# A graph stack on one core: the finish of each attention layer, whole or in seven batches of node tiles

### What does this kernel compute?

```
xw    = (h @ W).reshape(n, 6, C)
al_s  = sum(xw * a_src, -1);  al_d = sum(xw * a_dst, -1)
e     = leaky_relu(al_s[src] + al_d[dst], 0.2)
ex    = exp(e - segment_max(e, dst)[dst])
out   = segment_sum(xw[src] * ex / segment_sum(ex, dst)[dst], dst) + bias
```

### Which lines change?

Steps 2 to 6 above, with the stores and the 49 scatters of the following layer, become one block, `stage_relay`. POOL issues the 49 end gathers first, with a semaphore per batch, then the scatters for the next layer batch by batch; `stage_attention` gets a flag `send`, set for layer 1 alone, and without it issues no scatters. The arrays `vals`, `al_d` and `e_self` are kept over the layers and overwritten batch by batch. The masks, the merge, the turned rows, the product and the terms each work on seven tiles; the tails and the products, which DVE copied out before, are copied by ACT (the product of layer 3 by DVE, with the factor 1/6). SP stores each batch's rows when its terms are there.

```diff
-        def stage_attention(al_d, ch, width, val_of, run, tail, tmax, neg):
+        def stage_attention(al_d, ch, width, val_of, run, tail, tmax, neg, send):
...
-                    for k in range(NT):
-                        g.indirect_dma_start(out=starts_h, out_offset=bass.IndirectOffsetOnAxis(ap=start_d[:, k:k + 1], axis=0),
-                                             in_=al_d[:, k, :], in_offset=None).then_inc(c_st.sem, 16)
+                    if send:
+                        for k in range(NT):
...
-        def stage_tails(tail, tmax, n_sums):
+        def stage_relay(layer, run, tail, tmax, vals, al_d, e_self, got, res):
...
+                @block.gpsimd
+                def _(g):
+                    for k in range(NT):
+                        g.indirect_dma_start(out=got[:, k, :], out_offset=None, in_=run,
+                                             in_offset=bass.IndirectOffsetOnAxis(ap=end_d[:, k:k + 1], axis=0)).then_inc(c[k // TB].sem, 16)
+                    if not last:
+                        for it in range(NB):
+                            g.wait_ge(sem("al_for_pool"), 1)
...
+                            for k in range(it * TB, (it + 1) * TB):
+                                g.indirect_dma_start(out=starts_h, out_offset=bass.IndirectOffsetOnAxis(ap=start_d[:, k:k + 1], axis=0),
+                                                     in_=al_d[:, k, :], in_offset=None).then_inc(c_st.sem, 16)
+
+                @block.sync
+                def _(sp):
+                    if not last:
+                        for it in range(NB):
+                            sp.wait_ge(sem("rows_for_store"), 1)
...
+                            sp.dma_start(nodes_of(tab_gat)[:, lo:hi, :], vals[:, lo:hi, :]).then_inc(c_tab.sem, 16)
+                            sp.dma_start(nodes_of(tab_h)[:, lo:hi, :], al_d[:, lo:hi, :]).then_inc(c_tab.sem, 16)
...
+                @block.tensor
...
+                    sum_tails(0)
+                    for it in range(NB):
+                        if it + 1 < NB:
+                            sum_tails(it + 1)
+                        take("mean_ready")
+                        for lo, hi, _ in parts:
+                            take("turn_free")
+                            for k in range(TB):
+                                ins = pe.transpose(tp[0:hi - lo, k, :], mean[it % 2][:, k, lo:hi], ident[:, :])
+                            ins.then_inc(sem("turned"), 1)
+                        for _ in parts:
+                            take("turned_copied")
+                        take("product_free")
+                        for k in range(TB):
+                            for n, (_, _, w) in enumerate(parts):
+                                ins = pe.matmul(acc[:, k, 0:res_w], turned[n][:, k, :], w[:, :], start=(n == 0), stop=(n == len(parts) - 1))
+                        ins.then_inc(sem("product_ready"), 1)
...
+                @block.scalar
...
+                    tails_in(0)
+                    for it in range(NB):
+                        take("args_ready")
+                        step(a.activation(args[:, :, :, :], args[:, :, :, :], ACT.Exp))
+                        a.sem_inc(sem("exps_done"), 1)
+                        if it + 1 < NB:
+                            tails_in(it + 1)
+                        for n, (lo, hi, _) in enumerate(parts):
+                            take("turned")
+                            step(a.copy(turned[n][:, :, :], tp[0:hi - lo, :, :]))
+                            a.sem_inc(sem("turn_free"), 1)
+                            a.sem_inc(sem("turned_copied"), 1)
+                        if not last:
+                            take("product_ready")
+                            a.copy(xw[it % 2][:, :, :], acc[:, :, 0:res_w])
+                            new = mean[it % 2][:, :, :] if layer == 2 else acc[:, :, 0:res_w]
+                            step(a.copy(vals[:, it * TB:(it + 1) * TB, NH:HW], new))
+                            a.sem_inc(sem("product_free"), 1)
+                            a.sem_inc(sem("xw_ready"), 1)
...
+                @block.vector
...
+                    def mark(it):
+                        step(v.tensor_scalar(hot[it % 2][:, :], iota[:, :], rel[:, it:it + 1], None, ALU.is_equal))
+                        v.sem_inc(sem("hot_ready"), 1)
+
+                    def finish(it):
...
+                        take("tails_in")
...
+                        v.wait_ge(c[it].sem, c[it].base + 16 * TB)
...
+                        v.sem_inc(sem("args_ready"), 1)
+                        take("exps_done")
...
+                        v.sem_inc(sem("mean_ready"), 1)
+
+                    def follow(it):
...
+                        if last:
+                            take("product_ready")
+                            step(v.tensor_scalar(res[:, lo:hi, :], acc[:, :, 0:res_w], 1.0 / NH, None, ALU.mult))
...
+                            return
+                        take("xw_ready")
...
+                            step(v.tensor_tensor(prod[:, :, :], xw[it % 2][:, :, :], row(B(f"L1_gnn_a_{name}{layer + 1}"), sh), ALU.mult))
+                            step(v.tensor_reduce(out_, prod[:, :, :].rearrange("p t (h c) -> p t h c", h=NH), AXX, ALU.add))
+                        v.sem_inc(sem("rows_for_store"), 1)
+                        v.sem_inc(sem("al_for_pool"), 1)
...
+                    mark(0)
+                    for it in range(NB):
+                        if it + 1 < NB:
+                            mark(it + 1)
+                        finish(it)
+                        if it:
+                            follow(it - 1)
+                    follow(NB - 1)
...
-                        stage_tails(tail, tmax, n_sums)
...
-                            stage_ends(run, end_d, open_d, got, tail[:, :], tails)
...
-                            vector_stage(finish, exps)
...
-                            stage_linear(mean, [(0, W3H, w3a[:, :]), (W3H, 2 * W3H, w3b[:, :])], FX, o3)
...
+                            stage_relay(layer, run, tail, tmax, vals, al_d, e_self, got, o3)
```

More of the change, by code:

```diff
@@ L2164, in stage_tails @@
                 scale = sb(st, "scale", [P, NH])
-                keys = ps(st, "keys", [P, P])
-                peaks = [ps(st, f"peaks{n}", [P, NH // 2, P]) for n in range(2)]
+                rel = sb(st, "rel", [P, NB])
+                hot = [sb(st, f"hot{b}", [P, TB * P]) for b in range(2)]
+                tl = [sb(st, f"tails{b}", [P, TB, FT]) for b in range(2)]
+                args = sb(st, "args", [P, TB, 3, NH])
+                mx = sb(st, "mx", [P, TB, NH])
+                mean = [sb(st, f"mean{b}", [P, TB, NH * width]) for b in range(2)]
@@ new lines, in stage_relay, with peaks @@
+                turned = [sb(st, f"turned{n}", [hi - lo, TB, P]) for n, (lo, hi, _) in enumerate(parts)]
+                xw = [sb(st, f"xw{b}", [P, TB, res_w]) for b in range(2)]
+                prod = sb(st, "prod", [P, TB, res_w])
+                tacc = ps(st, "tacc", [P, TB, tstride])
+                tp = ps(st, "tp", [P, TB, P])
+                acc = ps(st, "acc", [P, TB, rstride])
+                keys = acc[:, 0, 0:P]
+                def peaks(n):
+                    return tp[:, 4 * n:4 * n + NH // 2, :]
@@ L2228, in _ @@
                     v.sem_inc(dve_step, -1)
+                    step(v.tensor_scalar(rel[:, :], iota[:, 0:NB], -float(TB * P), open_d[:, 0:1], ALU.mult, ALU.add))
+                    mark(0)
+                    for it in range(NB):
+                        if it + 1 < NB:
[4 more added lines that the diff above has]
+                    follow(NB - 1)
+                for k in c:
+                    k.base += 16 * TB
+                if not last:
+                    c_st.base += 16 * NT
+                    c_tab.base += 32 * NB
         def program():
@@ L2456, in val_of @@
                             return x.rearrange("p j (h c) -> p h c j", h=NH)
[L2457 to L2460 removed]
+                        stage_attention(al_d, CC if last else CH, width, val_of, run, tail, tmax, neg_d, layer == 1)
@@ L2523, in exps @@
[L2523 to L2530 removed]
+                            got = sb(s2, "got", [P, NT, n_sums + NH])
```

245 lines of the change are left out of this document (127 added, 118 removed).

### Where does the old version spend its time?

The page is one execution under the profiler, slowest core; times in us unless marked ns, Lnnn a source line. Parts: engine busy times, 40 slices in busy tenths (PEclk is TensorE's granted clock), DMA queues, the critical chain, the costliest instruction groups (busy, mean ns, idle before and its releaser), DMA issues. The chain is left out here.

```text
span 11945.2 us, 83966 instructions
## 1 busy us (share of the span) xinstructions
PE 3289.1 (28%) x19713; PEld 2075.0 (17%) x19713; DVE 5551.0 (46%) x6621; ACT 2435.2 (20%) x3526; POOL 6580.8 (55%) x6784
## 2 busy tenths in 40 slices
PE   2444102763333334353000100010000100026787
PEld 1333101331111112343000100010000100013544
DVE  7444584445555555376555322222222488861201
ACT  0222252432222222121000001110110144420000
POOL 0777674007777776474777477756776366730000
PEclk9555556985555555576555555555555555558799
DMA  7000123878888887000666311112111233317798
GB/s 291 3 3 3 36 104 109 345 295 264 265 262 266 269 266 226 8 0 21 188 187 188 69 34 38 35 26 33 35 35 34 28 103 99 103 62 285 290 408 354
DMA packets 586703, 1693.43 MB, mean 142 GB/s; under 512 B 267403, under 2 KB 322098, under 8 KB 568529
## 3 DMA queue, kind: packets, MB, share of 16 engines
q0 software_dynamic: 292720, 608.23, 18.9%
q1 hardware_dynamic: 229888, 722.30, 16.3%
q10 hardware_dynamic: 63952, 361.30, 7.9%
HBM read 1016.07 MB, written 675.24 MB: 142 GB/s over the span
## 5 line engine op out<-in xcount | busy, mean ns | idle before, releaser
L1986 POOL DMA_INDIRECT ring<-tab_gat,at x2352 | 2240.2, 952 | 812.0 <-issue 719.5
L710 POOL DMA_INDIRECT ring<-z_stn,at x1568 | 1514.5, 966 | 1217.1 <-POOLq L707 721.5
L1507 PE MATMUL pair_acc<-pair_w,pair_cell 32*112 32x384 f32 (+1 forms) x1120 | 778.8, 877 | 1273.0 <-PEq L1504 1273.0
L564 POOL DMA_INDIRECT sorted<-rows,at x784 | 796.5, 1016 | 534.9 <-POOLq L562 303.1
L710 POOL DMA_INDIRECT ring<-z_conv,at x784 | 768.6, 980 | 388.2 <-issue 251.8
L2172 PE MATMUL keys<-spot,ones 128*128 128x128 f32 x6 | 2.3, 487 | 3474.6 <-PEq L2171 3474.6
L1086 POOL DMA_INDIRECT adj<-val_a,at_a x784 | 767.6, 979 | 334.6 <-issue 254.5
L1253 PE MATMUL acc<-tile,parts 128*96 128x448 f16 (+1 forms) x3430 | 728.0, 361 | 256.1 <-DVE parts L1177 139.8
L2097 DVE COPY peak<-peak 128x6 f32<-128x6 f32 x112 | 19.4, 173 | 1405.4 <-DVEq L2096 1405.4
L882 PE MATMUL acc<-tail,hot 128*128 128x49 f32 (+4 forms) x588 | 147.3, 435 | 1800.1 <-PEq L880 1800.1
L1902 DVE COPY corner_banks<-w 128x56 f32 (+1 forms) x140 | 35.7, 255 | 1259.8 <-DVEq L811 1259.8
(11 more groups left out here) (454 smaller groups left out, 10066.9 us busy)
## 6 DMA issues: line engine op xcount, KB each, us to landing
tile<-adj SPq DMA_DIRECT2D x490, 784.0 KB, 21.4
z_stn<-block ACTq DMA_DIRECT2D x245, 800.0 KB, 4.5
z_conv<-pair_block ACTq DMA_DIRECT2D x224, 700.0 KB, 6.4
run_gat<-out_rows SPq DMA_DIRECT2D x56, 1596.0 KB, 5.3
adj<-zero SPq DMA_DIRECT2D x49, 1568.0 KB, 38.6
run_basis<-out_rows SPq DMA_DIRECT2D x28, 1750.0 KB, 5.8
ring<-tab_gat,at POOLq DMA_INDIRECT x2352, 2.4
run_gat<-out_rows SPq DMA_DIRECT2D x56, 672.0 KB, 3.3
```

Source lines behind the costliest of these rows:

```text
L564: g.indirect_dma_start(out=dest, out_offset=bass.IndirectOffsetOnAxis(ap=at[b][:, k:k + 1], axis=0), in_=rows[b][:, k, :], in_offset=None) ...
L710: g.indirect_dma_start(out=view(bufs[b], k), out_offset=None, in_=table, in_offset=bass.IndirectOffsetOnAxis(ap=at[n][b][:, k:k + 1], axis ...
L1507: last = pe.matmul(self.acc[g][0:self.nodes, n, 0:(hi - lo) * self.fo], self.cell[:, :], cols, start=True, stop=True)
L1986: g.indirect_dma_start(out=ring[b][:, k, :], out_offset=None, in_=tab_gat, in_offset=bass.IndirectOffsetOnAxis(ap=at[b][:, k:k + 1], axis= ...
```

### How long did it take before?

| | |
|---|---|
| median of three runs | 11931.38 us |
| the profiled execution, its own time | 11947.03 us |
| its span, first to last instruction | 11945.2 us |
| DVE busy | 5551.0 us, 46% of the span |
| POOL busy | 6580.8 us, 55% |
| PE busy | 3289.1 us, 28% |
| ACT busy | 2435.2 us, 20% |
| mean granted clock of TensorE | 0.586 of full speed |

### Faster or slower?

Faster: a run takes 2.4% less time than it did.

The changed kernel takes 11660.04 us (median of 8 runs, 11638.77 to 11672.31) against 11942.45 for the kernel before (8 runs). The ratio is 0.9762, with an interval of 0.9751 to 0.9774: faster by 282 us, where the forecast had 292. Its profiled execution took 11657.61 us with a span of 11655.9, which is 289.3 less than the span before.

What follows compares the result with a forecast made beforehand. No engine's sum bounds the kernel; the change touches three serial seams, 738 us in all. Gains of 103.7 + 136 + 52 = 292 us give 11931.4 - 292 = 11639 us; range: gain 240 to 310, at 65%.

Steps and rivals of the forecast that it cites:

- The seams as serial paths: Three stretches between attention sweeps, 239.4, 289.9 and 209.0 us, run serially and lie wholly on the path setting the end.
- the batches did not cost more: Rival, 14%: in all three seams batches cost more, with periods of 20, 24 and 25 us; gain 180, time 11751.
- the faster case: Rival, 17%: POOL isn't slowed and ACT's order costs nothing; seams of 126, 145 and 145 us, gain 322, time 11609.
- POOL was not starved: Rival, 3%: in the seams each gather and scatter waits on DVE; the change is slower, time about 11980.
- POOL's row in the first seam: 49 gathers and 49 scatters in one block at 1.36 us each beside DVE: 133.4 us, ends 123.6 and 165.6.
- The 1.05 us: Sign to look for: indirect DMAs in the seam take about 1.05 us; over 1.4 would mean the sharing was misjudged.
- one rule: Two-SBUF-input DVE instructions and SBUF-reading GpSimd ones exclude each other throughout; up to 46 us in the first seam.
- The edge of 1 us: The block's end after each seam's last work, taken as 1 us, between 0.30 and 3.57.
- The wait at ACT's order: Next batch's exponentials queue behind this batch's product on ACT, so DVE stands; loops of 13.5, 16.1 and 18.7 us.
- The third seam: Up to the clearing of `y`, no scatters: seventh mean at 146.7, end at 156, edge 1; new length 157, gain 52.
- What stays: The attention sweep's own work is unchanged without the 49 scatters ahead; nothing is taken back there.
- The sum: Gains of 103.7, 136 and 52 over the three seams make 292 us, so 11931.4 - 292 = 11639.

Runs made afterwards that it cites:

- second experiment: The changed kernel, but DVE's first batch waits until the end gathers of all seven batches have landed; ratio 0.9876 to the kernel before.
- the exponentials ahead: The changed kernel, but ACT does the next batch's exponentials right after the first turned copy, before copies that wait for the product; 11652.75 us, ratio 0.9742.
- the small product: The changed kernel with the exponentials ahead, and layer 3's terms straight from a 36x12 product instead of 36x192, its copy and four DVE instructions; 11635.47 us, ratio 0.9736.
- the three edits together: The changed kernel with the exponentials ahead, the small product and the block closed without POOL's drain; 11634.7 us, ratio 0.9722 to the kernel before.

### Why the forecast held, and where its steps missed

**The seams as serial paths.** Right. The gain lies in them, 284.2 of 289.1 us, and of the rivals none came about: the batches did not cost more, and of the faster case only POOL's near lack of slowing came. POOL was not starved: the longest transfer of the three seams took 2.37 us. (The 620 and 3100 ns that the forecast sets beside that rival stand in the Trainium skill, SBUF — State Buffer, not in the box that it names but under "A bandwidth-pool intuition that's wrong (but worth ruling out)"; no run here shows them.)

**POOL's row in the first seam, 98 x 1.36 = 133.4 us.** Mis-sized (and 98 x 1.36 is 133.3). It took 8056.12 - 7929.68 = 126.4, near the lower end of 123.6; the share of DVE in it, put at 0.1 us for each transfer, is (126.4 - 123.6)/98 = 0.03. The gathers' mean says the same: 990 ns, and 952 where DVE stood still (second experiment). The 1.05 us that the forecast wanted to see for a transfer are 0.99 in the first seam, 1.07 and 1.13 in the second.

The forecast weighed one rule against this term. The timeline of the second seam shows what it looks like when it does bite, with DVE's terms (L2362 the product of two tiles, L2363 the sum along an axis) beside POOL's scatters:

```profile
9212.45 1.56 DVE L2362 TENSOR_TENSOR prod<-xw,L_gnn_a_src 128x1344 f32<-128x1344 f32 x1 [2.57 <-DVEq L2306]
...
9212.60 2.26 POOL L2204 DMA_INDIRECT starts_h<-al_d,start_d  x1 [0.30 <-issue]
...
9214.16 1.55 DVE L2363 TENSOR_REDUCE vals<-prod 128x42 f32<-128x1344 f32 x1
...
9215.16 0.97 POOL L2204 DMA_INDIRECT starts_h<-al_d,start_d  x1 [0.30 <-issue]
...
9215.86 1.56 DVE L2362 TENSOR_TENSOR prod<-xw,L_gnn_a_dst 128x1344 f32<-128x1344 f32 x1
...
9216.43 1.83 POOL L2204 DMA_INDIRECT starts_h<-al_d,start_d  x1 [0.30 <-issue]
```

The scatter that starts 0.15 us into the product ends 9214.86 - 9214.01 = 0.85 us behind it; the one that starts 0.57 into the next ends 9218.26 - 9217.42 = 0.84 behind it. Both waited for the product's end. The scatter beside the sum along an axis, one input and nearly the same length, took 0.97 as without a neighbour. The Trainium skill (SBUF — State Buffer, "Who interferes with whom") says that a DVE instruction with two SBUF inputs contends with a GpSimd instruction that reads SBUF, under an exclusive lock, and that a reduction never contends on this chip; these rows agree. The same section tells of a probe in which a `tensor_tensor` did not stall a DMA; here it does, and the indirect transfers read their row numbers from SBUF. The price therefore grows with the length of single two-input instructions: 0.03 us for each transfer in the first seam with instructions of 0.2 to 0.47 us, gathers of 1.07 us on average in the second, where some of them last 1.56, and of 1.26 in the third, where they last 1.78. The share of DVE's time that they fill counts as well: with the exponentials ahead DVE leaves fewer gaps in the third seam, and the same instructions make it 1.35.

**The edge of 1 us.** Wrong: 8.98 and 8.97 us. The forecast took 1 between 0.30, the gap of two gathers, and 3.57, an edge behind a store; the row that bore on it, the 4.35 us behind 49 end gathers, was in the trace and was not used. The run without the drain shows what it is. In the first seam this miss and POOL's cancel: 135.7 - 7.0 + 8.0 comes out at 136.7, with 137.3 measured, so that its length is right by luck. In the second, where POOL's row was not the bound, nothing cancels it, and it is the whole miss: the last terms were forecast at 141 and came at 9217.56 + 1.55 - 9079.78 = 139.3, the last scatters at 151 and came at 150.0, and 160.2 is 153 with 8 more for the edge and 1 less ahead of it.

**The wait at ACT's order.** Right in place, and nearly in size: from the third batch on mostly 2.3 us ahead of the products in the first seam, 0.85 in the second, 2.0 to 3.8 in the third (1.5 to 3 were forecast for the first and the third), with periods of 13.4, 16.4 and 18.1 us where 13.8, 17.0 and 18.7 stood; taking the order away removed these waits. That it costs something only where ACT's loop is on the path (nothing in the first seam) was in the forecast as POOL "isn't held up". The second batch's long wait of 8.19 us in the second seam was in it too (40.0 - 23.9 against a period of 17.0 less a `follow`), but not that it is worth 6 us by itself.

**The third seam.** 156.6 for 157, and this too is luck in part. The loop is 0.6 us shorter than forecast for each batch (its terms add up to 18.8, where 18.7 was taken), and the end is longer. DVE's seventh mean, PE's first matmul of the last product and DVE's last scaling:

```profile
10476.45 1.73 DVE L2345 TENSOR_TENSOR mean<-got,mx 128x1512 f32<-128x1512 f32 x1
...
10484.85 0.61 PE L2253 MATMUL acc<-w3a,turned 108*128 108x32 f32 x2 [1.51 <-PEq L2224]
...
10491.16 0.39 DVE L2356 TENSOR_SCALAR o<-acc 128x224 f32<-128x224 f32 x1 [12.24 <-DVEq L2306]
```

The mean is ready at 10476.45 + 1.73 - 10335.95 = 142.2 and not at 146.7, some 4.5 us sooner. The product, priced at 3.2 us by the one of layer 1, takes the 6.3 us from 10484.85 to 10491.16, as it is made of two halves.

**What stays.** Missed by 5 us: the sweep behind the second seam takes 1096.0 us and took 1102.1. This brought the total nearer to the forecast than the seams alone, by luck again. Over all kernels, most with one profile each, the sweep has one of two lengths: 1095 to 1097 in the changed kernel and in most of the experiments, and 1101 to 1104 in the kernel before, with the scatters back in the sweep, and in both kernels with the small product. With the small product alone DVE's busy time in it is that of the changed kernel within 2 us, and the idle time ahead of one line of the loop (L2098) is 43.4 us over the sweep, where it was 37.1. With the three edits together 3.3 us more stand there and 3.0 ahead of another line (L2139). Why is open.

**The sum.** 292 forecast, 282 measured by the medians and 289 by the profiled spans; the profiled run of before was 15.6 us above the median that the forecast started from, and the medians of before range over 40 us (11931.38 to 11972.19).

### What carries over to other kernels?

Where one engine after another works through a whole layer, as here, cutting the layer into batches pays about the sum of the rows less the longest of them, and the longest row with its head and tail is then the seam: find out which engine's row it is in each seam, since only a cut there goes on paying (the same edit on ACT's order gave 0, 6 and 5.5 us). Price the end of a block as an item of its own, by the engine that works last in it: here moving POOL's transfers to the end of a block brought an edge of 9 us twice, which nothing hid. For sharing between DVE and POOL look at the two-input instructions beside the transfers, at how long a single one lasts and at how much of DVE's time they fill, and not at DVE's busy share as a whole.

### What was not expected of the hardware?

- The edge at the end of a block in which POOL works last: 8.32 us behind 98 indirect transfers, 9.47 behind 119 (4.35 behind 49, where SP waited for the landing besides), the same behind a gather as behind a scatter, and largely not the landing, as the edge grew by 1.33 us when POOL was told to wait for that first; with the block closed without POOL's drain the next transfer followed in 0.30.
- In one seam, beside one engine, a scatter of 0.97 us took 2.26 beside a product of 1.56 us and 0.97 beside a sum of 1.55.
- The same sweep, instruction by instruction, has two lengths that lie some 5 to 8 us apart, in programs that differ in other parts; the cause is open.
